# A transformer layer on eight cores: the second stage's transposes in rounds of two tiles by four feature blocks, evicted 128x256, and the reciprocal right behind the statistics

## The chip, the cores and the metric

The kernel runs on the 8 cores of one Trainium2 chip. Each core computes one element of the batch of eight, and no data passes between cores. The metric is the device time in microseconds (us) of the slowest core.

## The reference

```python
def _layernorm(x): return (x - mean(x)) / sqrt(var(x) + 1e-5)      # over the last axis

def attn(x, Wqkv, bqkv, Wout, bout):
    q, k, v = split(einsum('btd,de->bte', x, Wqkv) + bqkv, 3)
    q = q / norm(q); k = k / norm(k)
    kv = sum(k * v, axis=-2, keepdims=True)                         # over the 4096 tokens
    return einsum('btd,de->bte', q * kv, Wout) + bout

def ffn(x, g1, b1l, w1, b1, g2, b2l, w2, b2):
    h = layer_norm(x) * g1 + b1l
    h = gelu(einsum('bsd,hd->bsh', h, ternary_quant(w1)) + b1)
    h = layer_norm(h) * g2 + b2l
    return einsum('bsh,dh->bsd', h, ternary_quant(w2)) + b2

x = x + attn(_layernorm(x), ...)     # x: 8 x 4096 x 1024
x = x + ffn(_layernorm(x), ...)      # hidden size 4096
```

`ternary_quant` rounds each weight times a scale (one over the mean of the magnitudes) to -1, 0 or 1 and divides by the scale.

## The kernel before, in words

The 4096 tokens of a core are 32 tiles of 128 (NT = 32), in 8 groups of four (NG = 8). There are three stages. The first makes keys and values and their sum over the tokens (to some 285 us). The second, which the change touches, makes the queries, the attention output, the residual x2 and the normalized, transposed input of the feed-forward part (some 285 to 580 us). The third is the feed-forward part (the rest).

Every engine has its own instruction list, written out by hand, and the engines meet only through semaphores. In the second stage the lists are loops over a slot for each tile t = 4s + i, with i from 0 to 3.

- **TensorE** (lines 766 to 777), in slot t: `attn(s, i)`, 16 matmuls of 512 columns into one of the two buffers `patt` (L750); then `q_mm(s + 1, 2i)` and `q_mm(s + 1, 2i + 1)`, 8 matmuls each, the queries of the next group (L695), to which I refer as the even and the odd q; then `z_transposes(t - 1)`, 8 transposes of 128 columns into `zps`, one PSUM bank (L721). `attn(s, i)` of a slot with i = 0 also has `query_norms(s)` in it (L729), which waits until GpSimd has added up the squares of that group. The last group has no queries to make for a next one; sums over the columns of the quantized weights stand there instead (L708). The transposes of tile 31 come behind chunk m = 2 of the third stage.
- **VectorE** (lines 999 to 1019), in slot t: for i = 0 the reciprocal of the query norms (L1003); `residual` (L988, from `patt`); two clips of quantized weight halves (L968); `stats` of the new x2 (L853 to L856); `z_evac(t - 1)` (L976), eight tensor_scalar instructions from `zps` to `z1T`, which apply gain and bias of a feature block; `rstd` (L861, L863), which waits for ScalarE's square root; a third clip. `z_evac(31)` comes behind chunk m = 2 of the third stage.
- **ScalarE** (lines 562 to 587), in slot t: the odd q chunk of slot t - 1 (a copy, L533, and a square, L537); the square root for tile t - 1 (L434); the store of x2; one weight half rounded (L515); `z1_norm(t - 1)` (L548), which writes the normalized tile to one of two halves of `z1`; the norms' square root for i = 0 (L577); a second weight half; the even q chunk of slot t; a third weight half. `z1_norm(t)` waits for `rsd`, which L863 raises, and from t = 2 on for the transposes of tile t - 2.
- **GpSimd** (lines 397 to 403), in slot t: `xb(t + 1)`, which adds the output bias to the input tile of the next slot (L378, 128x1024), and two `norm_add` (L390, or L387 for the first), each behind the square of a q chunk.
- **SyncE** loads the input tiles, four ahead.

`zps` has one buffer: the transposes wait on `zev` until the eviction before them is through. Other waits that matter are x2d (a `patt` buffer is free again), r2d and q2d (a rounded half is there, its buffer is free), and y1_mm's wait for `zev` of its group in the third stage.

Of the kernel before, what the change touches and what calls it, by code (L numbers as in the profile page):

```python
# [17 lines left out]
D = 1024  # L18
# [29 lines left out]
def build_program(T):  # L48
    NT = T // 128
# [27 lines left out]
    z1T = sb("z1T", [128, 8 * T], BF16)  # L77
# [221 lines left out]
    with es, nc.Block() as block:  # L299
# [126 lines left out]
        def _(sc):  # L426
# [114 lines left out]
            def z1_norm(t):  # L541
                st = stA[:, (t % 4) * 16:(t % 4 + 1) * 16]
                sc.wait_ge(rsd.h, NT + t + 1)
                if t == 0:
                    sc.wait_ge(knd.h, NT)
                if t >= 2:
                    sc.wait_ge(zpm.h, t - 1)
                z1d.inc(sc.activation(out=z1[:, (t % 2) * D:(t % 2 + 1) * D],  # L548
                                      in_=xslot(NT + t), func=AF.Identity,
                                      scale=st[:, 15:16], bias=st[:, 13:14]))  # L550
# [72 lines left out]
        def _(te):  # L623
# [88 lines left out]
                if r1 == 32:  # L712
                    csm.inc(mm)

            def z_transposes(t):
                te.wait_ge(z1d.h, t + 1)
                if t >= 1:
                    te.wait_ge(zev.h, t)
                zs = z1[:, (t % 2) * D:(t % 2 + 1) * D]
                for c in range(8):  # L720
                    mm = te.transpose(out=zps[:, c * 128:(c + 1) * 128],  # L721
                                      in_=zs[:, c * 128:(c + 1) * 128],
                                      identity=identb[:, :])
                zpm.inc(mm)

            def query_norms(s):
# [39 lines left out]
            for t in range(NT):  # L766
                s, i = t // 4, t % 4
                if t == NT - 1:
                    column_sums(24, 32)
                attn(s, i)  # L770
                if s + 1 < NG:
                    q_mm(s + 1, 2 * i)
                    q_mm(s + 1, 2 * i + 1)
                elif t < NT - 1:
                    column_sums(8 * i, 8 * i + 8)
                if t >= 1:
                    z_transposes(t - 1)


            def y1_mm(g, m):  # L780
# [32 lines left out]
            for g in range(NG):  # L813
                for m in range(32):
                    y1_mm(g, m)
                    if g == 0 and m == 2:
                        z_transposes(NT - 1)
                    if g == 0 and m == 8:
                        te.wait_ge(x2d.h, NT)
                        te.wait_ge(sell.h, 16)  # L820
                        for part in range(2):
                            for hh in range(2):
                                mm = te.matmul(out=y2p[1 - part][:, hh * 512:(hh + 1) * 512],
                                               lhsT=selb[0:4, part * 128:(part + 1) * 128],
                                               rhs=rowsb[0:4, hh * 512:(hh + 1) * 512],
                                               start=True, stop=True)
                            bcm.inc(mm)
                y2_mm(g, 0)
                te.wait_ge(aqd.h, 32 * g + 32)
                te.wait_ge(asd.h, 32 * g + 32)  # L830
                for i in range(4):
                    te.matmul(out=mis[:, 24 + i:25 + i],
                              lhsT=accs[:, (g % 2) * 512 + i * 128:(g % 2) * 512 + (i + 1) * 128],
                              rhs=onesf[:, 0:1], start=True, stop=True)
                    mm = te.matmul(out=mis[:, 28 + i:29 + i],
                                   lhsT=accq[:, (g % 2) * 512 + i * 128:(g % 2) * 512 + (i + 1) * 128],
                                   rhs=onesf[:, 0:1], start=True, stop=True)
                smm.inc(mm)
                for i in range(1, 4):
                    y2_mm(g, i)  # L840

        @block.vector
        def _(dv):
# [126 lines left out]
                                         scalar1=1.0, scalar2=-1.0, op0=ALU.min,  # L970
                                         op1=ALU.max, saturate=False))

            def z_evac(t):
                dv.wait_ge(zpm.h, t + 1)
                for c in range(8):
                    last = dv.tensor_scalar(  # L976
                        out=z1T[:, c * T + t * 128:c * T + (t + 1) * 128],
                        in0=zps[:, c * 128:(c + 1) * 128],
                        scalar1=cols[:, C_G1 + c:C_G1 + c + 1],
                        scalar2=cols[:, C_B1L + c:C_B1L + c + 1],  # L980
                        op0=ALU.mult, op1=ALU.add)
                zev.inc(last)
# [15 lines left out]
                                     in1=cols[:, C_BQ:C_BQ + 8], op=ALU.mult))  # L998
            for t in range(NT):
                s, i = t // 4, t % 4  # L1000
                if i == 0:
                    dv.wait_ge(qns.h, s + 1)
                    dv.reciprocal(out=qst[:, (s % 2) * 8 + 4:(s % 2) * 8 + 8],  # L1003
# [8 lines left out]
                for h in halves[t][:2]:  # L1012
                    clip2(h)
                stats(NT + t)
                if t >= 1:
                    z_evac(t - 1)
                rstd(NT + t)
                for h in halves[t][2:]:
                    clip2(h)


            def h4_chunk(g, m):
# [30 lines left out]
            for g in range(NG):  # L1053
                for m in range(32):
                    h4_chunk(g, m)
                    if g == 0 and m == 2:
                        z_evac(NT - 1)
                    if g == 0 and m == 9:
                        dv.wait_ge(bcm.h, 1)
                        cbd.inc(dv.tensor_scalar(out=cs2b[:, :], in0=y2p[1][:, :],  # L1060
# [69 lines left out]
```

## Time and profile before

| what | value |
|---|---|
| time, median of 2 runs | 1537.29 us (1510.67 and 1563.91) |
| time of the profiled execution | 1501.45 us |
| its span on the slowest core (core 2) | 1499.9 us |
| spans of the eight cores | 1491.1 to 1499.9 us |
| mean granted TensorE clock of the cores | 0.986 to 0.989 |
| TensorE matmuls busy | 1436.6 us, 96% of the span |
| VectorE / ScalarE / GpSimd busy | 64% / 49% / 50% |
| L976, 128x128 eviction, x256 | 67.2 us, 338 ns each |

The profiled execution is one run of the program on the slowest of its cores; 1.55 us of its time lie around the span. An engine's busy share is an average over all three stages. The granted clock is given as a part of TensorE's full speed. Durations in a row are those of the instruction (or of the run of equal instructions that the row merges, as x8), idle time before it stands in square brackets with what ended it. Consecutive instructions of one engine overlap a little, so the time from one start to the next is shorter than the duration.

### The profile page before, as it was taken

Reading aid. Unit: us, or ns where it says so; the run is one execution under the profiler, and the core shown is the slowest. Engines: PE = TensorE matmul, PEld = TensorE weight load, DVE = VectorE, ACT = ScalarE, POOL = GpSimd, SP = SyncE. Lnnn points to the kernel's source line nnn. Section 1 sums busy time; section 2 is a strip of 40 time slices with the busy share of each in tenths; the row PEclk is TensorE's granted clock in tenths of the full one; section 3 lists DMA queues with packets and bytes.
Section 4 is the critical chain, followed back from the end, with each engine's and each line's share of the span. In section 5 each row is a group of like instructions: output and inputs, shape, how many; then the busy total and the mean of one; then the engine's idle time right before and its main releaser. Section 6 shows DMA issues by size and latency. Waiting matters only on the chain.

```text
span 1499.9 us, 22687 instructions; the slowest of 8 cores (1491.1 to 1499.9 us)
## 1 busy us (share of the span) xinstructions
PE 1436.6 (96%) x6948; PEld 660.4 (44%) x6948; DVE 962.6 (64%) x1536; ACT 737.0 (49%) x1142; POOL 751.5 (50%) x453
## 2 busy tenths in 40 slices
PE   5899889989999898999999999999999999999998
PEld 2444344434444443444444444444444444444443
DVE  3687679738979886852942942952952952962961
ACT  2376768567777764622721721731731730730730
POOL 2234233366565552751951961960960970970870
PEclk9999999999999999999999999999999999999999
DMA  9599999647677662002002002002002002002001
GB/s 186 142 267 263 288 271 297 189 134 242 211 235 218 221 197 99 2 34 80 1 29 85 1 29 84 1 29 84 2 27 86 1 19 89 6 15 87 12 14 44
DMA packets 53121, 162.01 MB, mean 108 GB/s; under 512 B 6149, under 2 KB 6153, under 8 KB 53001
## 3 DMA queue, kind: packets, MB, share of 16 engines
q10 hardware_dynamic: 29810, 84.53, 18.4%
q1 hardware_dynamic: 18584, 67.65, 13.5%
q0 software_dynamic: 4608, 8.39, 3.6%
q8 instruction: 58, 0.95, 0.3%
q14 instruction: 61, 0.50, 0.1%
HBM read 135.37 MB, written 33.55 MB: 113 GB/s over the span
## 4 chain that ended last, share of the span: by engine, by line
PE 77%; DMA 9%; DVE 5%; ACT 3%; DVEq 2%; issue 2%; POOL 1%; ACTq 1%; POOLq 0%; SPq 0%
PE y1p L791 30%; PE y2p L807 29%; DMA wst<-w1t 6%; PE kvps L650 6%; PE patt L750 4%; PE q0ps L695 2%; PE q1ps L695 2%; DMA wkv<-wqkv 2%; DVE z1T L976 1%; DVE xr L988 1%; DVEq L855 1%; DVEq L992 1%; DMA xr<-x 1%; PE zps L721 1%; DMA wst<-w2t 1%
## 5 line engine op out<-in xcount | busy, mean ns | idle before, releaser
L791 PE MATMUL y1p<-z1T,w1q 128*128 128x512 bf16 x2048 | 457.8, 381 | 5.2 <-ACT h4r L607 5.2
L417 POOL TENSOR_TENSOR accq<-accq,sqb 128x512 f32<-128x512 f32 x248 | 421.5, 1700 | 51.3 <-ACT sqb L595 18.7
L807 PE MATMUL y2p<-w2q,h4T 128*128 128x512 fp8e4 x2048 | 444.6, 379 | 0.0
L607 ACT ACTIVATE h4r<-y1p,cols_sb,mc 128x512 bf16<-128x512 f32 x256 | 197.1, 770 | 331.6 <-PE y1p L791 323.5
L1029 DVE TENSOR_SCALAR h4T<-h4r,cols_sb 128x512 bf16<-128x512 bf16 x256 | 296.0, 1156 | 53.0 <-ACT h4r L607 52.8
L791 PEld LDWEIGHTS y1p<-z1T,w1q 128*128 128x128 fp8e4 x2048 | 195.3, 98 | 265.6 <-issue 46.2
L807 PEld LDWEIGHTS y2p<-w2q,h4T 128*128 128x128 bf16 x2048 | 200.4, 98 | 239.9
L650 PE MATMUL kvps<-wkv,z1T 128*128 128x512 bf16 x1024 | 233.7, 388 | 0.0
L595 ACT ACTIVATE sqb<-h4r 128x512 f32<-128x512 bf16 x256 | 160.6, 627 | 86.1 <-POOL accq L417 85.8
L1049 DVE SCALAR_TENSOR_TENSOR x2r<-y2p,sB,x2r 128x1024 f32<-128x1024 f32 x32 | 41.1, 1284 | 233.3 <-PE y2p L807 232.8
L414 POOL COPY accq<-sqb 128x512 f32<-128x512 f32 x8 | 7.0, 877 | 347.9 <-ACT sqb L595 347.9
L352 POOL TENSOR_TENSOR acc<-acc,vb 128x1024 f32<-128x1024 f32 x32 | 75.8, 2369 | 201.8 <-DVE vb L905 201.8
L1038 DVE TENSOR_TENSOR accs<-accs,h4r 128x512 f32<-128x512 f32 x248 | 168.4, 679 | 0.0
L650 PEld LDWEIGHTS kvps<-wkv,z1T 128*128 128x128 bf16 x1024 | 100.8, 100 | 119.0 <-issue 10.1
L750 PE MATMUL patt<-wout_sb,qT 128*128 128x512 bf16 x512 | 117.4, 380 | 1.1 <-ACT sq L537 1.1
L390 POOL TENSOR_TENSOR nacc<-nacc,sq 128x512 f32<-128x512 f32 x56 | 71.0, 1268 | 70.4 <-ACT sq L537 69.7
L455 ACT ACTIVATE wst<-wst 128x1024 f32<-128x1024 f32 x64 | 67.1, 1049 | 36.9 <-DMA wst<-w1t 28.6
L378 POOL TENSOR_TENSOR xr<-xr,boutb 128x1024 f32<-128x1024 f32 x32 | 80.2, 2507 | 1.0 <-DMA xr<-x 1.0
L515 ACT ACTIVATE r<-wst,cst,mc 128x512 int8<-128x512 f32 x88 | 71.3, 810 | 7.7 <-DVE w2q L968 5.4
L422 POOL TENSOR_TENSOR x2r<-x2r,beta2b 128x1024 f32<-128x1024 f32 x32 | 74.0, 2344 | 0.0
L750 PEld LDWEIGHTS patt<-wout_sb,qT 128*128 128x128 bf16 x512 | 48.9, 99 | 53.3 <-issue 2.0
L976 DVE TENSOR_SCALAR z1T<-zps,cols_sb 128x128 bf16<-128x128 bf16 x256 | 67.2, 338 | 5.1 <-PE zps L721 4.5
(102 smaller groups left out, 1143.1 us busy)
## 6 DMA issues: line engine op xcount, KB each, us to landing
xr<-x SPq DMA_DIRECT2D x64, 512.0 KB, 5.4
wst<-w1t ACTq DMA_DIRECT2D x52, 512.0 KB, 7.0
wst<-w2t ACTq DMA_DIRECT2D x32, 512.0 KB, 5.9
x2scr<-xr ACTq DMA_DIRECT2D x32, 512.0 KB, 3.7
wst<-w2t ACTq DMA_DIRECT2D x64, 256.0 KB, 4.0
x2r<-x2scr SPq DMA_DIRECT2D x32, 512.0 KB, 3.3
out<-x2r SPq DMA_DIRECT2D x32, 512.0 KB, 2.6
wst<-w1t ACTq DMA_DIRECT2D x24, 256.0 KB, 4.4
```

The source lines that it names most:

```text
L352: acd.inc(gp.tensor_tensor(out=acc[:, :], in0=acc[:, :], in1=vb[:, :], op=ALU.add))
L378: xbd.inc(gp.tensor_tensor(out=xslot(n), in0=xslot(n), in1=boutb[:, :], op=ALU.add))
L417: aqd.inc(gp.tensor_tensor(out=a, in0=a, in1=b, op=ALU.add))
L595: sqd.inc(sc.activation(out=sqb[:, (m % 2) * 512:(m % 2 + 1) * 512], in_=h4r[:, (m % 4) * 512:(m % 4 + 1) * 512], func=AF.Square))
L607: gld.inc(sc.activation(out=h4r[:, (m % 4) * 512:(m % 4 + 1) * 512], in_=y1p[m % 2][:, :], func=AF.Gelu, scale=mc[:, 0:1], bias=cols[:, C_ ...
L650: mm = te.matmul(out=ps[:, hh * 512:(hh + 1) * 512], lhsT=z1T[:, c * T + j * 128:c * T + (j + 1) * 128], rhs=wkv[:, w0:w0 + 512], start=(c ...
L750: mm = te.matmul(out=patt[t % 2][:, hh * 512:(hh + 1) * 512], lhsT=qblock(s, c, i), rhs=wout[:, c * D + hh * 512:c * D + (hh + 1) * 512], ...
L791: mm = te.matmul(out=y1p[m % 2][:, :], lhsT=w1q[:, c * H + m * 128:c * H + (m + 1) * 128], rhs=z1T[:, c * T + g * 512:c * T + (g + 1) * 51 ...
L807: mm = te.matmul(out=y2p[t % 2][:, hh * 512:(hh + 1) * 512], lhsT=h4T[:, m * 512 + i * 128:m * 512 + (i + 1) * 128], rhs=w2q[:, m * D + hh ...
L976: last = dv.tensor_scalar(out=z1T[:, c * T + t * 128:c * T + (t + 1) * 128], in0=zps[:, c * 128:(c + 1) * 128], scalar1=cols[:, C_G1 + c:C ...
L1029: h4d.inc(dv.tensor_scalar(out=h4T[:, m * 512:(m + 1) * 512], in0=hr, scalar1=cols[:, C_G2 + m:C_G2 + m + 1], scalar2=None, op0=ALU.mult))
L1038: asd.inc(dv.tensor_tensor(out=a, in0=a, in1=hr, op=ALU.add))
```

## The change

The transposes are no longer made tile by tile but in rounds. Round n works on the pair of tiles 2(n // 2) and 2(n // 2) + 1 and on four of the eight feature blocks: blocks 0 to 3 if n is even, 4 to 7 if it is odd. It is 8 transposes, as before, which put both tiles of a block side by side in `zps`, and four evictions of 128x256 instead of eight of 128x128. There are 32 rounds, as there were 32 tiles.

On TensorE a round with n even stands at the end of slot n + 2 (even slots), a round with n odd behind `attn` and ahead of the two q of slot n + 2 (odd slots). Rounds 30 and 31 stand behind chunks m = 2 and m = 4 of the third stage. On VectorE the eviction of round t - 3 stands at the head of slot t, ahead of the norms' reciprocal and `residual`, and `rstd` follows `stats` with nothing in between. Round 29 is evicted behind the last slot, rounds 30 and 31 behind chunks 2 and 4 of the third stage. `z1_norm(t)` waits for both rounds of the pair before its own.

```diff
 z1_norm:
                 if t >= 2:
-                    sc.wait_ge(zpm.h, t - 1)
+                    sc.wait_ge(zpm.h, 2 * (t // 2))
 TensorE:
-            def z_transposes(t):
-                te.wait_ge(z1d.h, t + 1)
-                if t >= 1:
-                    te.wait_ge(zev.h, t)
-                zs = z1[:, (t % 2) * D:(t % 2 + 1) * D]
-                for c in range(8):
-                    mm = te.transpose(out=zps[:, c * 128:(c + 1) * 128],
-                                      in_=zs[:, c * 128:(c + 1) * 128],
-                                      identity=identb[:, :])
+            def z_round(n):
+                te.wait_ge(z1d.h, 2 * (n // 2) + 2)
+                if n >= 1:
+                    te.wait_ge(zev.h, n)
+                for c in range(4):
+                    d = (4 * (n % 2) + c) * 128
+                    for i in range(2):
+                        mm = te.transpose(out=zps[:, c * 256 + i * 128:c * 256 + (i + 1) * 128],
+                                          in_=z1[:, i * D + d:i * D + d + 128],
+                                          identity=identb[:, :])
                 zpm.inc(mm)
...
                 attn(s, i)
+                if t >= 3 and t % 2 == 1:
+                    z_round(t - 2)
                 if s + 1 < NG:
                     q_mm(s + 1, 2 * i)
                     q_mm(s + 1, 2 * i + 1)
                 elif t < NT - 1:
                     column_sums(8 * i, 8 * i + 8)
-                if t >= 1:
-                    z_transposes(t - 1)
+                if t >= 2 and t % 2 == 0:
+                    z_round(t - 2)
...
-                    if g == 0 and m == 2:
-                        z_transposes(NT - 1)
+                    if g == 0 and m in (2, 4):
+                        z_round(NT - 3 + m // 2)
 VectorE:
-            def z_evac(t):
-                dv.wait_ge(zpm.h, t + 1)
-                for c in range(8):
+            def z_evac(n):
+                dv.wait_ge(zpm.h, n + 1)
+                for c in range(4 * (n % 2), 4 * (n % 2) + 4):
+                    o = c * T + (n // 2) * 256
                     last = dv.tensor_scalar(
-                        out=z1T[:, c * T + t * 128:c * T + (t + 1) * 128],
-                        in0=zps[:, c * 128:(c + 1) * 128],
+                        out=z1T[:, o:o + 256],
+                        in0=zps[:, (c % 4) * 256:(c % 4 + 1) * 256],
...
             for t in range(NT):
                 s, i = t // 4, t % 4
+                if t >= 3:
+                    z_evac(t - 3)
                 if i == 0:
                     dv.wait_ge(qns.h, s + 1)
...
                 stats(NT + t)
-                if t >= 1:
-                    z_evac(t - 1)
                 rstd(NT + t)
                 for h in halves[t][2:]:
                     clip2(h)
+            z_evac(NT - 3)
...
-                    if g == 0 and m == 2:
-                        z_evac(NT - 1)
+                    if g == 0 and m in (2, 4):
+                        z_evac(NT - 3 + m // 2)
```

## Rows read from the trace of the kernel before

**Rows 1.** Waits of TensorE in the second stage: total us, times, longest us

```profile
PE zps L721 <- ACT z L548: 5.3, 5, 1.5
PE mis L729 <- POOL nacc L390: 5.0, 4, 1.6
```

**Rows 2.** Timeline of TensorE: start us, us; first slot, quiet slots, slot with norms, last

```profile
323.64 3.62 PE L750 MATMUL patt<-wout_sb,qT 128*128 128x512 bf16 x16
...
428.93 3.62 PE L750 MATMUL patt<-wout_sb,qT 128*128 128x512 bf16 x16
432.38 1.89 PE L695 MATMUL q0ps<-z1T,wq 128*128 128x512 bf16 x8
...
435.84 0.61 PE L721 MATMUL zps<-identb,z 128*128 128x128 bf16 x8
...
443.64 3.19 PE L750 MATMUL patt<-wout_sb,qT 128*128 128x512 bf16 x14
446.70 1.02 PE L729 MATMUL mis<-onesf,nacc 128*128 128x1 f32 x8
...
451.91 3.62 PE L750 MATMUL patt<-wout_sb,qT 128*128 128x512 bf16 x16
...
542.65 3.19 PE L750 MATMUL patt<-wout_sb,qT 128*128 128x512 bf16 x14
```

**Rows 3.** Timeline of VectorE over one quiet slot

```profile
425.37 1.28 DVE L988 SCALAR_TENSOR_TENSOR xr<-patt,qst,xr 128x1024 f32<-128x1024 f32 x1 [0.72 <-PE patt L750]
426.82 0.76 DVE L968 TENSOR_SCALAR w2q<-r 128x512 fp8e4<-128x512 int8 x2 [0.16 <-issue]
...
428.85 0.21 DVE L856 BATCH_NORM_AGGREGATE stA<-stA 128x2 f32<-128x12 f32 x1
429.20 2.11 DVE L976 TENSOR_SCALAR z1T<-zps,cols_sb 128x128 bf16<-128x128 bf16 x8
431.22 0.16 DVE L861 RECIPROCAL stA<-stA 128x1 f32<-128x1 f32 x1
431.46 0.41 DVE L863 SCALAR_TENSOR_TENSOR stA<-stA 128x1 f32<-128x1 f32 x1
431.79 0.41 DVE L968 TENSOR_SCALAR w2q<-r 128x512 fp8e4<-128x512 int8 x1
```

**Rows 4.** Timeline of ScalarE and GpSimd beside that slot

```profile
427.07 0.78 ACT L533 ACTIVATE qT<-q0ps,kvc 128x512 bf16<-128x512 f32 x1 [0.68 <-PE q0ps L695]
...
429.03 0.77 ACT L533 ACTIVATE qT<-q1ps,kvc 128x512 bf16<-128x512 f32 x1
...
429.69 0.69 ACT L537 ACTIVATE sq<-q1ps,cols_sb 128x512 f32<-128x512 f32 x1
...
430.26 0.30 ACT L434 ACTIVATE stA<-stA,cst 128x1 f32<-128x1 f32 x1
...
430.58 1.27 POOL L390 TENSOR_TENSOR nacc<-nacc,sq 128x512 f32<-128x512 f32 x1 [0.68 <-ACT sq L537]
...
431.81 2.62 POOL L378 TENSOR_TENSOR xr<-xr,boutb 128x1024 f32<-128x1024 f32 x1
432.02 1.24 ACT L548 ACTIVATE z<-xr,stA 128x1024 bf16<-128x1024 f32 x1 [0.76 <-DVE stA L863]
...
433.17 0.80 ACT L515 ACTIVATE r<-wst,cst,mc 128x512 int8<-128x512 f32 x1
```

**Rows 5.** Timeline of GpSimd and VectorE in a slot that is late

```profile
504.43 2.35 POOL L378 TENSOR_TENSOR xr<-xr,boutb 128x1024 f32<-128x1024 f32 x1
504.53 2.26 DVE L863 SCALAR_TENSOR_TENSOR stA<-stA 128x1 f32<-128x1 f32 x1
```

**Rows 6.** Timeline of TensorE behind two waits close together (slot 12)

```profile
415.99 2.84 PE L695 MATMUL q0ps<-z1T,wq 128*128 128x512 bf16 x8
```

**Rows 7.** Timeline of ScalarE at the end of the second stage

```profile
579.08 1.24 ACT L548 ACTIVATE z<-xr,stA 128x1024 bf16<-128x1024 f32 x1 [2.08 <-DVE stA L863]
```

**Rows 8.** The first stage's eviction of transposes: duration ns min/median/max, first and last start

```profile
L880 DVE COPY z1T<-tps x32: 681/692/693, 25.2 to 272.5; 128x1024 bf16<-128x1024 bf16 x32
```

## The prediction

> **What bounds the kernel now.** The page puts TensorE's matmuls at 96% of the span, so I looked first at where the second stage keeps TensorE waiting. The waits view of that stretch shows two waits only [rows 1]: the transposes for ScalarE's normalized tile, 5.3 us in 5 waits, and the norm matmuls for GpSimd's sum of squares, 5.0 us. The timeline of TensorE then gives the pitch. From 428.93 to 443.64 two slots take 14.71 us, 7.35 each: `attn` 3.45, each q 1.73, transposes 0.44. A slot with the norms takes 8.27 (443.64 to 451.91). Slots 1 to 27 begin at 323.64 and end at 542.65 [rows 2]: 219.0 us, where 27 x 7.35 + 6 x 0.92 makes 204.0. So all waits and what follows them cost 15.0 us, and that is the most the stage could give back.
>
> Why does TensorE wait at all? VectorE is nearly full. In the quiet slot [rows 3] residual to clips is 1.45, residual to the end of the statistics 3.69, the eviction 2.0 (8 times 0.25 from start to start), reciprocal, bias and third clip some 0.9. A second thing stretches it: the small instruction L863, usually 0.16, took 2.26 in a late slot and ended at 506.79, with GpSimd's L378, which ran from 504.43 to 506.78 [rows 5]. In the quiet slot it took 0.41 and ended at 431.87, where GpSimd's `norm_add` ended at 431.85 [rows 3, 4]. I read that as one engine holding off the other: L863 and the clips do not run while GpSimd's tensor_tensor runs.
>
> **The change, part by part.**
>
> *Width of the eviction.* An instruction costs 0.25 from start to start for 128 columns. What do another 128 cost? The residual, 1.28 for 1024, against 0.16 for the one-element reciprocal [rows 3] makes 1.1 ns per column; the copy of 1024 bf16 columns out of PSUM took 692 ns in all [rows 8], so less (0.692 - 0.338) / 896 = 0.4 ns. A third bound is nothing. The 0.338 of the page for 128 columns is near to 0.2 fixed plus the first rate, so I take 0.13 more: 0.38 each, 1.53 for a round instead of 2.0 for a tile. Bounds: 1.0 (four times 0.25) and 1.6, by which Z below would be 0.5 less or 0.1 more, the sum -8 or +1. This takes 0.47 us of VectorE from each of 32 evictions. The Trainium skill's page "VectorE: DVE Perf Modes", in "The perf-mode tier table (the rule you actually need)", allows tensor_scalar out of PSUM up to twice the basic rate. No row of tensor_scalar here shows it. By it a round would be some 1.3 us (an estimate from that page), and the time some 3 us less.
>
> *TensorE.* The same 256 transposes, 0.44 us per eight; nothing gained or lost by itself.
>
> *The reciprocal moved behind the statistics.* It looks as if the chain to `z1_norm` became 2.0 us shorter. But `rstd` waits for ScalarE's square root, which is queued behind the odd q chunk of the same slot. Call the start of that chunk a. Then, by [rows 4], the square root starts at a + 1.23, `norm_add` at a + 1.55 and it ends at a + 2.82. The reciprocal could come at a + 1.6, L863 at a + 1.85, and there `norm_add` holds it to a + 2.84. That is where it ends today, too (429.03 + 2.84). So `z1_norm` starts at a + 2.99 before and after, and the eviction's 2.0 us, which today lie in this gap (429.20 to 431.22), were free. After the change the gap is idle. Between ends: if nothing held L863, the chain would be 0.8 shorter.
>
> *The eviction at the head of the slot.* It now comes behind the third clip, at a + 3.10, and its 1.53 us stand in front of `residual` (a + 4.63), and, in odd slots, in front of TensorE's `z_round`, which follows `attn` and waits for this eviction (zev). With 0.2 for the tail and the semaphore it starts at Z = a + 4.8, counted from the slot's start. Without a wait it would be 3.45. Behind it are queued both q of the slot, and all that follows.
>
> How large is a? The odd q ends 6.91 into an even slot and ScalarE can read 0.31 later (427.07, where the even q ended at 426.76, 5.18 behind 421.58) [rows 2, 4]. So a is at least -0.13 in an odd slot, Z at least 4.67, and each odd slot loses 1.2 us or more. ScalarE's order makes it worse. In an odd slot `z1_norm` now waits for the round just made (zpm), Z + 0.7. Behind it stand z1 1.15, a half 0.70, the even q chunk 1.23, a half 0.70: 3.78. So the odd chunk starts at Z + 4.5, and the slot is Z + 3.9 long: a = 0.6 in the even slot. There `residual` starts at 5.2, not 3.79; the third half waits for the first clip (q2d, 5.2 + 1.45 + 0.5 = 7.2), and a = 7.9 - 7.35 = 0.55 in the next odd slot. Z = 5.35, TensorE waits 1.9. This repeats. In a slot with norms `norm_add` ends at 0.6 + 2.82 = 3.4, where the norm matmuls start at 3.06 today (446.70): 0.45 with the semaphore; the slot is longer, a is 0.07 behind it, and the odd slot loses 1.4.
>
> Sum: odd slots 3 to 27 are 13, six of them behind a slot with norms: 7 x 1.9 + 6 x (1.4 + 0.45) = 24.4 us of waiting, against the 15.0 of today. GpSimd's L378 begins at a + 2.8, behind the point where L863 is through, and ends at a + 5.4, ahead of the clips at a + 6.1. So the 2.3 us stalls of [rows 5] go; their place is taken by a wait in every odd slot. +9.4.
>
> *The clock.* Behind two waits close together the even q took 2.84 instead of 1.89 [rows 6], the granted clock being at its lower level, 1.2 GHz; both q together cost some 1.9 more. TensorE did so twice in these slots, and stayed at 2.4 GHz behind single waits of up to 1.5. A wait of 1.9 with transposes behind it may drop it. I put a drop in four of the 13 odd slots, each less 0.3 that the next slot gives back (the odd q chunk then comes earlier against ScalarE's order): 4 x 1.6, +6; the ends are 0 and 13 x 1.6 = 21. The two of today are in the 15.0 and none is in the 24.4.
>
> *The end of the stage.* For tile 31 no q chunk stands in front of the square root. There the eviction really leaves the chain: `z1_norm(31)`, which waited 2.08 [rows 7], starts some 1.5 earlier, and with it the first Gelu. -1.5. Rounds 30 and 31 then take 0.5 less than eight narrow evictions each and more than the one that was there; VectorE waits for Gelu at that point, which hides them. The same holds for the SyncE loads behind zpm >= 32, which start some 2 us later and are needed at chunk 8. The wait of `z1_norm` in odd slots also delays a reload of an input slot by some 3 us; it is used more than a slot later.
>
> Sum: 9.4 + 6 - 1.5 = +14. 1501.45 + 14 = 1515.5 for an execution like the profiled one. The two timed runs are higher than it (1510.67 and 1563.91, median 1537.29), so that the time itself is less certain than the difference. On the lower run the same 14 makes 1524.7; I give 1525.
>
> **The rivals.**
>
> *A clip is caught.* In an even slot the second clip starts at 0.6 + 4.63 + 1.79 = 7.0, and the even `norm_add` at 5.49 + 1.56 = 7.05: a tie. If GpSimd comes first, the clip waits 1.27, the statistics end at 5.2 + 3.69 + 1.27 = 10.15, L863 would come 0.7 later at 10.85, behind the odd `norm_add`'s end at 7.9 + 2.82 = 10.7, and runs into L378, as in [rows 5], until 13.05. Then Z = 7.7, and each odd slot loses 4.2 instead of 1.9, with the clock drop of [rows 6] on top. 2.3 x 13 = 30 without it, and up to 13 x 4 = 55 with it. That is slower by over 2%: 1555 to 1580. For it: the tie. Against it: a dropped clock delays q and makes a 0.3 smaller, which lets the clip through. It decides from a = 0.6 on.
>
> *The chain really gets shorter.* If L863 can slip in ahead of `norm_add`, or ScalarE comes to the square root early, the third clip is through at about a + 2.0 and the eviction has 1.1 us more. Then Z is about 3.6, VectorE has 0.47 us more in a slot, and most of the 15.0 us go: -12, and -1.5 at the end: 1497 by 1510.67. For it: 256 columns in one instruction pay the fixed part once instead of twice. The Trainium skill's page "VectorE: DVE Perf Modes", in "The TRN2 errata — SBUF-src ops pay a fixed extra latency per instruction", has the same as a rule: many small tiles pay for each, wide ones once. Against it: [rows 4] put `norm_add` 0.3 ahead of L863. It decides where L863 starts before a + 1.55.
>
> *Nothing visible.* The waits move from norms and late tiles to the odd slots, clock drops stay at two: +5 or less, 1515.
>
> **How the numbers follow.** The forecast (waits in each odd slot, +5 to +22) 0.55; nothing visible, -3 to +5, 0.13; the clip caught, over +22, 0.20; the chain shorter, 0.12. A measurement of this kernel can tell about 2% from no change, some 30 us. Faster by that is nearly excluded, since 15.0 + 5 is all there is: 0.02. Slower by over 2% takes most of the caught clip: 0.17. Within 2%: 0.81. The range goes from 1497 (the shorter chain) to 1575 (the caught clip with drops, or the higher level of the two runs).
>
> **What would show it.** Right: TensorE waits with the transposes for VectorE's eviction in each odd slot, 1.2 to 2 us, 13 times, and a slot pair takes 16 to 17 us; VectorE is idle 1 to 1.6 us before L861, released by ScalarE; `residual` of even slots starts 5.2 into its slot; L863 still ends with `norm_add`; the eviction of 256 columns lasts 0.47. Wrong: pairs of 14.7 us (the shorter chain), or L863 or a clip of 2 us in each pair (the caught clip). An eviction well under 0.45 would mis-size Z. It would be all wrong if TensorE waited at another place, such as q for ScalarE's squares.

## The result, and the profile after the change

The changed kernel takes 1512.24 us (median of 22 runs) against 1507.24 for the kernel before (21 runs): ratio 1.0039, 95% interval 1.0021 to 1.0057. Of 1507.24 that is +5.9 us (3.2 to 8.6). In some executions of every kernel the cores of one die or of both show a lower granted clock and take longer; the medians in us include them, the ratios and their intervals leave them out. The forecast was +14: the direction was right, the size more than twice too large. The 1525 of the prediction also stood on 1510.67 for the kernel before, 3.4 above the 1507.24 found here. The change is within 2%, the case that got 0.81.

The waits view of TensorE for the second stage of the profiled execution (core 3, 319 to 574 us) answers to [rows 1]:

```profile
PE zps L722 <- DVE z1T L980: 16.5, 14, 1.4
PE mis L730 <- POOL nacc L390: 6.3, 8, 3.7
```

The five waits for ScalarE's tile are gone. In their place the transposes wait 14 times for VectorE's eviction. The wait of 3.7 belongs to slot 0, where the kernel before has it too, ahead of the stretch of [rows 1]. The windows view over slots 3 to 27 (1052 matmuls in both) shows what this costs. Columns: stretch, its length, then busy time of TensorE's matmuls, weight loads, VectorE, ScalarE and GpSimd with their instructions, granted clock, share and GB/s of DMA. After:

```profile
341.42:551.21 209.79, 192.19 (x1052) 93.41 (x1050) 155.02 (x333) 153.42 (x232) 123.34 (x75) 1.00 0.69 220
```

and before:

```profile
338.35:542.65 204.30, 194.04 (x1052) 94.81 (x1050) 178.04 (x432) 154.09 (x232) 121.69 (x76) 0.98 0.73 227
```

VectorE works 23 us less, and the stretch is 5.5 us longer. TensorE is idle for 209.79 - 192.19 = 17.6 us instead of 10.3, and the granted clock was 1.00 throughout: there is no drop to 1.2 GHz left, where before there were two.

Where VectorE's 23 us come from stands in the view by lines (minimum, median, maximum in ns):

```profile
L866 DVE SCALAR_TENSOR_TENSOR stA<-stA x64: 159/160/965, 10.5 to 587.6; 128x1 f32<-128x1 f32 x64
...
L980 DVE TENSOR_SCALAR z1T<-zps,cols_sb x128: 390/398/411, 344.7 to 601.8; 128x256 bf16<-128x256 bf16 x128
```

An eviction of 256 columns takes 0.398 us where one of 128 took 0.339 (four of them 1.36 against 2.11 for eight [rows 3]), and L866, which reached 2270 ns before [rows 5 show one of 2.26], never passes 0.97.

The timeline of one odd slot (slot 15, which starts at 441.79) answers to [rows 3, 4] and shows the whole new chain:

```profile
441.79 3.62 PE L751 MATMUL patt<-wout_sb,qT 128*128 128x512 bf16 x16
...
442.25 0.77 ACT L533 ACTIVATE qT<-q1ps,kvc 128x512 bf16<-128x512 f32 x1
...
443.49 0.30 ACT L434 ACTIVATE stA<-stA,cst 128x1 f32<-128x1 f32 x1
443.81 1.27 POOL L390 TENSOR_TENSOR nacc<-nacc,sq 128x512 f32<-128x512 f32 x1 [0.68 <-ACT sq L537]
443.89 0.16 DVE L864 RECIPROCAL stA<-stA 128x1 f32<-128x1 f32 x1 [0.81 <-ACT stA L434]
444.13 0.96 DVE L866 SCALAR_TENSOR_TENSOR stA<-stA 128x1 f32<-128x1 f32 x1
...
445.01 0.41 DVE L971 TENSOR_SCALAR w2q<-r 128x512 fp8e4<-128x512 int8 x1
445.04 2.60 POOL L378 TENSOR_TENSOR xr<-xr,boutb 128x1024 f32<-128x1024 f32 x1
445.35 1.35 DVE L980 TENSOR_SCALAR z1T<-zps,cols_sb 128x256 bf16<-128x256 bf16 x4
446.63 1.27 DVE L992 SCALAR_TENSOR_TENSOR xr<-patt,qst,xr 128x1024 f32<-128x1024 f32 x1
...
446.85 0.61 PE L722 MATMUL zps<-identb,z 128*128 128x128 bf16 x8 [1.44 <-DVE z1T L980]
...
447.56 1.24 ACT L548 ACTIVATE z<-xr,stA 128x1024 bf16<-128x1024 f32 x1 [2.59 <-PE zps L722]
```

Read it from the odd q chunk (442.25, this is a = 0.46). VectorE is idle 0.81 and then waits for the square root. L866 ends at 445.09 with GpSimd's `norm_add` (445.08), a + 2.84. The eviction starts at a + 3.10 and TensorE's round 1.50 later, 1.61 later in the slot than without a wait. ScalarE's `z1_norm` waits for that round. The end of the stage, from the same view: ScalarE's last `z1_norm`, whose wait for the statistics was 2.08 in [rows 7], and TensorE's wait of `y1` for the first Gelu:

```profile
587.93 1.24 ACT L548 ACTIVATE z<-xr,stA 128x1024 bf16<-128x1024 f32 x1 [0.66 <-DVE stA L866]
...
591.40 1.92 PE L794 MATMUL y1p<-z1T,w1q 128*128 128x512 bf16 x5 [3.74 <-ACT h4r L607]
```

### The profile page after: what moved, and what is told of

Read it like the earlier page. It is cut to its first block, busy times and chain, and to the rows that moved or that the text cites. A ratio compares the mean times of both kernels' runs of the same rounds, so it can differ in the third digit from the quotient of the medians.

```text
span 1510.2 us, 22559 instructions; the slowest of 8 cores (1498.4 to 1510.2 us)
## 1 busy us (share of the span) xinstructions
PE 1439.5 (95%) x6948; PEld 661.2 (44%) x6948; DVE 937.7 (62%) x1408; ACT 735.9 (49%) x1142; POOL 752.9 (50%) x453
## 3 DMA queue, kind: packets, MB, share of 16 engines
q1 hardware_dynamic: 18584, 67.65, 13.3%
## 4 chain that ended last, share of the span: by engine, by line
PE 67%; DMA 13%; issue 5%; ACT 5%; DVE 5%; DVEq 2%; ACTq 2%; POOL 1%; POOLq 0%; SPq 0%
PE y1p L794 30%; PE y2p L810 29%; DMA wst<-w1t 6%; DMA wst<-w2t 5%; PE kvps L650 2%; DMA wkv<-wqkv 2%; ACT sq L537 1%; ACT r L515 1%; DVE z1T L980 1%; ACT qT L533 1%; ACTq L506 1%; PE patt L751 1%; DVEq L858 1%; DVE w2q L971 1%; PE zps L722 1%
## 5 line engine op out<-in xcount | busy, mean ns | idle before, releaser
L650 PEld LDWEIGHTS kvps<-wkv,z1T 128*128 128x128 bf16 x1024 | 101.1, 100 | 118.8 <-issue 10.3
L378 POOL TENSOR_TENSOR xr<-xr,boutb 128x1024 f32<-128x1024 f32 x32 | 82.4, 2575 | 1.2 <-DMA xr<-x 1.2
L548 ACT ACTIVATE z<-xr,stA 128x1024 bf16<-128x1024 f32 x32 | 39.7, 1240 | 60.3 <-PE zps L722 47.8
```

The source lines that it names most:

```text
L378: xbd.inc(gp.tensor_tensor(out=xslot(n), in0=xslot(n), in1=boutb[:, :], op=ALU.add))
L650: mm = te.matmul(out=ps[:, hh * 512:(hh + 1) * 512], lhsT=z1T[:, c * T + j * 128:c * T + (j + 1) * 128], rhs=wkv[:, w0:w0 + 512], start=(c ...
```

## The experiments

The theory at the start: the loss is the wait in the odd slots; it comes from where the eviction was put (at the head of a slot, behind a chain that `norm_add` holds), ScalarE feeds it back, and the wider eviction is what keeps it small. Rivals: the place doesn't matter and the reciprocal does, or the width brings nothing. As a measure beside the time I use the distance from the first `attn` of the stage to the last, as mean over the 8 cores: 260.8 us for the kernel before, 269.6 for the changed one. Ratios are always to the kernel before.

### The eviction back in the gap, rounds and width kept

```diff
 VectorE, on the changed kernel:
-                if t >= 3:
-                    z_evac(t - 3)
...
                 stats(NT + t)
+                if t >= 2:
+                    z_evac(t - 2)
                 rstd(NT + t)
...
-            z_evac(NT - 3)
```

> The changed kernel with the eviction moved back into the gap: round t - 2 is evicted in slot t between the statistics and the reciprocal; rounds of two tiles and 128x256 stay. If the loss is made by the eviction's place: no wait of the transposes for VectorE is left (the eviction ends 1.5 us into the next slot, attn at 3.45), the wait at the norms stays at 0.4, 1.3 us are lost again at the end of the stage: 16 us less than the changed kernel, ratio to the kernel before 0.993. If the loss is made by the rounds of two tiles themselves (the normalization of a pair waits for both rounds, ScalarE is late): transposes wait for ScalarE, or the norms wait for over 1 us, and the ratio is 1.000 or more.

Measured: 1499.73 us, 0.9922 (0.9878 to 0.9967); once more 1498.54, 0.9925 (0.9902 to 0.9948). Distance 253.5, the second time 252.0, which also shows how far one profiled execution of a kernel can be from the next. In the waits of TensorE in the stage (core 6, the slowest) none for an eviction is left, only those for the norms, of which 3.7 is slot 0's:

```profile
PE mis L730 <- POOL nacc L390: 8.5, 8, 3.7
```

> The kernel of the eviction in the gap once more, beside its variants: ratio to the kernel before 0.992 within 0.003.

So this is the fastest version, and the place of the eviction costs 16 to 18 of the 269.6 us. Between `stats` and `rstd` VectorE has nothing else to do, because the square root comes only at a + 1.24.

### Narrow evictions, at the head and in the gap

```diff
 z_evac, on the changed kernel:
-                    last = dv.tensor_scalar(
-                        out=z1T[:, o:o + 256],
-                        in0=zps[:, (c % 4) * 256:(c % 4 + 1) * 256],
+                    for j in range(2):
+                        last = dv.tensor_scalar(
+                            out=z1T[:, o + j * 128:o + (j + 1) * 128],
+                            in0=zps[:, (c % 4) * 256 + j * 128:(c % 4) * 256 + (j + 1) * 128],
...
```

At the head:

> The changed kernel with the same rounds evicted by eight instructions of 128x128 instead of four of 128x256, at the same place. By my theory the eviction's length counts in full in odd slots, and again through the third half and the odd q chunk: 0.7 us more in slots behind norms, 1.3 in the others: 14 us more than the changed kernel, ratio to the kernel before 1.013. If VectorE's idle time in front of the reciprocal (0.6 to 1.5 us a slot) takes it up: no more than 3 us, ratio 1.004 to 1.006.

In the gap (this edit and the one before together):

> The eviction in the gap, by eight instructions of 128x128 instead of four of 128x256: the fourth corner of place and width. The statistics end 3.7 us behind the residual; 2.0 more us end before GpSimd's sum (2.8 behind the odd q chunk's start) lets L866 go. If the gap hides the eviction whatever its width: 0 to 3 us more than with the wide one, ratio to the kernel before 0.992 to 0.995, and no wait of the transposes for VectorE. If the wide instruction itself is what makes the version in the gap faster than the kernel before: some 10 us more, ratio 0.999.

Measured at the head: 1.0270 (1.0183 to 1.0357), a wide interval, since the ratio rests on two executions only (1557.21 and 1551.27); distance 303.3. In the gap: 1515.73, 1.0039 (1.0025 to 1.0053), distance 266.6. Both missed what was expected, and both on the same side.

| ratio to before | at the head | in the gap |
|---|---|---|
| 8 x 128x128 | 1.0270 | 1.0039 |
| 4 x 128x256 | 1.0039 | 0.9922 |

The narrow one in the gap tests the prediction's sentence that the eviction there is free. It is not. The timeline of VectorE and GpSimd with narrow evictions in the gap (core 0), two slots:

```profile
415.61 0.16 DVE L866 SCALAR_TENSOR_TENSOR stA<-stA 128x1 f32<-128x1 f32 x1
415.62 2.36 POOL L378 TENSOR_TENSOR xr<-xr,boutb 128x1024 f32<-128x1024 f32 x1
415.71 2.56 DVE L971 TENSOR_SCALAR w2q<-r 128x512 fp8e4<-128x512 int8 x1
...
421.78 2.09 DVE L981 TENSOR_SCALAR z1T<-zps,cols_sb 128x128 bf16<-128x128 bf16 x8
422.57 1.27 POOL L390 TENSOR_TENSOR nacc<-nacc,sq 128x512 f32<-128x512 f32 x1 [0.67 <-ACT sq L537]
423.79 0.15 DVE L864 RECIPROCAL stA<-stA 128x1 f32<-128x1 f32 x1
423.80 2.35 POOL L378 TENSOR_TENSOR xr<-xr,boutb 128x1024 f32<-128x1024 f32 x1
...
424.02 2.14 DVE L866 SCALAR_TENSOR_TENSOR stA<-stA 128x1 f32<-128x1 f32 x1
```

In the first slot the third clip meets L378 and is held for 2.56. In the second the eviction ends at 423.87, `norm_add` at 423.84 and L378 starts at once. L866 comes 0.2 too late for the hole between the two and is held for the length of L378. A wide eviction would have ended 0.7 earlier. The counts over the stage say the same: L866 took more than 1.5 us 5 to 9 times on each core with narrow evictions in the gap, and at most once with wide ones (the same instruction in the kernel before, L863: 4 to 7 times). TensorE's waits for the norms are 14.2 us on core 0, against 8.5 in the wide version. So the gap carries a round as long as L866 is in place before L378, and 0.7 us more of eviction cost 13 to 15 us of distance. At the head the same 0.7 us cost 33.7. There the timeline (core 3) shows this in a plain slot pair:

```profile
424.15 1.26 POOL L390 TENSOR_TENSOR nacc<-nacc,sq 128x512 f32<-128x512 f32 x1 [1.08 <-ACT sq L537]
424.23 1.80 DVE L971 TENSOR_SCALAR w2q<-r 128x512 fp8e4<-128x512 int8 x2 [0.16 <-issue]
...
425.79 0.82 ACT L515 ACTIVATE r<-wst,cst,mc 128x512 int8<-128x512 f32 x1 [1.84 <-DVE w2q L971]
...
426.52 0.76 ACT L533 ACTIVATE qT<-q1ps,kvc 128x512 bf16<-128x512 f32 x1
...
431.83 0.61 PE L722 MATMUL zps<-identb,z 128*128 128x128 bf16 x8 [3.77 <-DVE z1T L981]
```

The first clip comes just behind the start of the even `norm_add` and is held: the two clips take 1.80 instead of 0.76. ScalarE's third half waits 1.84 for them, and the odd q chunk behind it starts 2.08 into its slot (424.44) instead of 0.46. L866 is not pushed into L378 here; it takes 0.95. Six of the seven plain odd slots wait 3.77 in this way on each core (on core 3 five of them), where the changed kernel has some 1.4. The odd slots behind norms wait 1.82 instead of 1.08, which is the 0.7 itself. The chain that the prediction described for its rival, the second clip caught and L866 run into L378, stands in one slot of core 3 and on no other core:

```profile
462.49 1.83 DVE L971 TENSOR_SCALAR w2q<-r 128x512 fp8e4<-128x512 int8 x2 [0.16 <-issue]
...
466.53 2.32 DVE L866 SCALAR_TENSOR_TENSOR stA<-stA 128x1 f32<-128x1 f32 x1
...
471.35 1.01 PE L722 MATMUL zps<-identb,z 128*128 128x128 bf16 x8 [5.05 <-DVE z1T L981]
```

The transposes behind that wait take 1.01 instead of 0.61: the clock granted from 470 to 476 us was 0.50, 1.2 GHz. Over the stage (338 to 600 us) it was 0.94, so that part of the 33.7 is clock.

### The reciprocal moved in the kernel before

The kernel before with `rstd` and the third clip directly behind `stats`, and `z_evac(t - 1)` behind the clip:

```diff
                 stats(NT + t)
-                if t >= 1:
-                    z_evac(t - 1)
                 rstd(NT + t)
                 for h in halves[t][2:]:
                     clip2(h)
+                if t >= 1:
+                    z_evac(t - 1)
```

> The kernel before with one part of the change alone: rstd right behind the statistics, the eviction of eight 128x128 behind the third clip. If the eviction was free in the gap before (my theory): the normalized tile is not a bit earlier (L548 still some 3.0 us behind the odd q chunk's start, since L863 still ends with GpSimd's sum), VectorE waits 1.4 us in front of the reciprocal, and VectorE's loop (clip, half, q chunk, held L863, clip, eviction 2.0) is 7.8 us against a slot of 7.35, so 0.4 a slot once the slack is used up: 9 to 15 us of waits in place of the 15 of today, ratio 0.998 to 1.003. If moving the reciprocal shortens the way to the normalized tile by the eviction's 2.0 us: the 5 waits of the transposes for ScalarE go, ratio 0.994.

Measured: 1541.14, 1.0177 (1.0122 to 1.0232), distance 292.3. The expected size was far too small. The waits of the engines in the stage (core 7):

```profile
PE mis L729 <- POOL nacc L390: 22.7, 8, 3.7
ACT r L515 <- DVE w2q L968: 18.1, 14, 2.2
...
PE zps L721 <- DVE z1T L976: 7.8, 7, 1.5
```

The norms wait 2.71 us in each slot that has them but slot 0. The narrow eviction behind the clip pushes `residual` and the next clips into `norm_add`, and ScalarE's halves then wait for the clips, 18.1 us in all, with the q chunks behind them. One such place in its timeline:

```profile
460.06 1.26 POOL L390 TENSOR_TENSOR nacc<-nacc,sq 128x512 f32<-128x512 f32 x1 [0.98 <-ACT sq L537]
460.23 1.71 DVE L968 TENSOR_SCALAR w2q<-r 128x512 fp8e4<-128x512 int8 x2 [0.16 <-issue]
```

So an eviction behind the third clip is costly without rounds too. Taken apart in this order, the change is: rounds, narrow and in the gap, +0.4%; their move to the head, +2.3%; the width, -2.3%. A loss and a gain of some 35 us each stand behind the 5.9; both rest on the version with the wide interval, so each is known to some 13 us either way. By distance they are 36.7 and 33.7. What the first step, the rounds, costs its 0.4% by was not settled.

### The round between the two q on TensorE

```diff
                 attn(s, i)
+                if s + 1 < NG:
+                    q_mm(s + 1, 2 * i)
                 if t >= 3 and t % 2 == 1:
                     z_round(t - 2)
                 if s + 1 < NG:
-                    q_mm(s + 1, 2 * i)
                     q_mm(s + 1, 2 * i + 1)
```

> The changed kernel with one edit: in odd slots the round of transposes stands behind the even q, not behind attn. Theory A (TensorE loses time only because the head-of-slot eviction, the end of the chain square root, held L866, clip, eviction, is 1.1 to 1.4 us later than attn's end): the even q covers 1.73 us, so the 14 waits of the transposes for VectorE vanish, about 17 us less than the changed kernel, ratio to the kernel before 0.992. Theory B (ScalarE's z1_norm waits in odd slots for the round that was just made, and the odd q chunk queued behind it delays the next square root): the round now comes later, the odd q chunk starts 2.3 us into the even slot instead of 0.6, and the transposes wait again, about 1 us each: 3 us less at most, ratio 1.001 or more, with waits at the norms of 1.5 us instead of 0.4.

Measured: 1527.45, 1.0102 (1.0059 to 1.0144), distance 282.4. With 1.7 us more in front of the round, TensorE should hardly wait for the eviction, and the kernel should be faster, if TensorE's order were the whole matter. It is slower. The waits of ScalarE and TensorE on its slowest core:

```profile
ACT z L548 <- PE zps L722: 46.2, 14, 3.8
...
PE mis L730 <- POOL nacc L390: 16.6, 8, 3.7
...
PE zps L722 <- DVE z1T L981: 9.0, 6, 2.0
```

`z1_norm` waits for the later round, ScalarE's odd chunk and GpSimd's sum of squares come later behind it, and the norms wait 2.09 in six of seven places (0.37 in the changed kernel). The clock adds to it (last section).

### ScalarE's normalize behind the even q chunk

In odd slots `z1_norm(t - 1)` stands behind the even q chunk instead of ahead of it:

```diff
-                if t >= 1:
+                if t >= 1 and t % 2 == 0:
                     z1_norm(t - 1)
...
                     q_chunk(s + 1, 2 * i)
+                if t % 2 == 1:
+                    z1_norm(t - 1)
```

> The changed kernel with one edit on ScalarE: in odd slots the normalization of the even tile, which waits for the round just made, stands behind the even q chunk and no longer ahead of the second half. If ScalarE's order feeds back (my schedule): the third half and the odd q chunk then come 1.1 us later, 1.7 us into the even slot instead of 0.6; the norms wait 1.4 us instead of 0.4, the transposes 2.4 or more in slots not behind norms: 12 to 22 us more than the changed kernel, ratio to the kernel before 1.012 to 1.020. If ScalarE's standing still for the round (2.6 to 3.1 us in each odd slot) is idle time that costs something by itself: the waits shrink and the time falls by up to 5 us, ratio 1.000.

Measured: 1540.82, 1.0208 (1.0181 to 1.0234), distance 296.0, just above what was expected. The wait for the round isn't removed by a better place for it: the chain statistics, `z1_norm`, transposes, eviction is then later by the chunk, and the plain odd slots wait 2.0 to 3.2 us.

### The small instruction by tensor_scalar

The bias of the normalization (mean times reciprocal, negated) has two one-column tensors as inputs. tensor_scalar takes the second as its scalar and so reads one tensor:

```diff
-                rsd.inc(dv.scalar_tensor_tensor(out=st[:, 13:14], in0=st[:, 12:13],
-                                                scalar=-1.0, in1=st[:, 15:16],
-                                                op0=ALU.mult, op1=ALU.mult))
+                rsd.inc(dv.tensor_scalar(out=st[:, 13:14], in0=st[:, 12:13],
+                                         scalar1=st[:, 15:16], scalar2=-1.0,
+                                         op0=ALU.mult, op1=ALU.mult))
```

On the changed kernel:

> The changed kernel; the bias of the normalization (L866) is made by tensor_scalar with one tensor input, not by scalar_tensor_tensor with two; nothing else. If only an instruction with two tensor inputs out of SBUF (or a clip) is held while GpSimd adds: L866 takes 0.2 us, the normalization of tiles in even slots starts 0.8 us earlier (2.2 behind the odd q chunk instead of 3.0), but the third clip is then held in its place until GpSimd's sum ends, so the eviction and the waits of the transposes stay (1.1 to 1.4 us, 13 or 14 times): ratio to the kernel before 1.002 to 1.006. If what holds L866 is not GpSimd's instruction but something that ends with it by chance: the clip is not held either, the eviction starts 1 us earlier and the waits nearly go, ratio 0.994. If tensor_scalar is held just the same: no difference at all, L866 0.96 us.

On the kernel before:

> The kernel before with the same edit of the bias (L863). The waits for the normalized tile (5.3 us in 5 waits) came where L863 ran into GpSimd's L378 and took 2.2 us. If tensor_scalar is not held: these waits go, the clip behind it is held instead and delays only the residual: 3 to 8 us less, ratio 0.995 to 0.998. If it is held as well: 1.000.

On the fastest version:

> The eviction in the gap with the same edit of the bias. Its normalized tiles are early enough, and the norms wait for GpSimd, not for VectorE: no difference to the eviction in the gap, ratio 0.990 to 0.994, whichever way tensor_scalar behaves; only if late slots with L866 held by L378 still cost it something would it be up to 2 us less.

Measured: changed kernel 1518.93, 1.0045 (1.0027 to 1.0064), distance 269.2; kernel before 1503.83, 0.9950 (0.9931 to 0.9969), distance 254.7; fastest version 1500.62, 0.9935 (0.9914 to 0.9955). The instruction in the changed kernel, by lines:

```profile
L866 DVE TENSOR_SCALAR stA<-stA x64: 212/214/216, 10.8 to 591.5; 128x1 f32<-128x1 f32 x64
```

It is never held. But the third clip is held in its place, as the timeline of the same kernel shows:

```profile
441.44 1.26 POOL L390 TENSOR_TENSOR nacc<-nacc,sq 128x512 f32<-128x512 f32 x1 [0.67 <-ACT sq L537]
...
441.77 0.21 DVE L866 TENSOR_SCALAR stA<-stA 128x1 f32<-128x1 f32 x1
441.90 1.09 DVE L971 TENSOR_SCALAR w2q<-r 128x512 fp8e4<-128x512 int8 x1
442.13 1.24 ACT L548 ACTIVATE z<-xr,stA 128x1024 bf16<-128x1024 f32 x1
...
442.91 1.36 DVE L980 TENSOR_SCALAR z1T<-zps,cols_sb 128x256 bf16<-128x256 bf16 x4
```

`z1_norm` of that slot starts 0.69 behind `norm_add` instead of 1.43, the eviction 1.47 instead of 1.54: what waits for the clip gained nothing. In the kernel before the same line is worth 0.5%, since there the eviction stands ahead of it and only `z1_norm` behind it matters. It is never held there either; the third clip is, 7 to 11 times on a core, and TensorE's waits don't show it. TensorE's waits for the normalized tile [rows 1] are gone (core 2, the stage); three for the norms are left, the longest that of slot 0:

```profile
PE mis L729 <- POOL nacc L390: 6.9, 3, 3.7
```

This bounds what the rounds and the width bring by themselves. With the edit the kernel before is at 0.9950 and the fastest version at 0.9935, and the intervals overlap (distances 254.7 and 252.0). Once the small instruction is no longer held, the wide eviction in the gap shows no gain that is clear of the noise. With the counts above, this says that most of its 0.8% is the same gain as that of the one-line edit: the instruction stays out of the way of L378. The rounds with the wide eviction against plain tiles with it, both in the gap, were not compared.

### The gap, with the last slot and ScalarE's halves put in order

On the fastest version, the last slot's eviction went behind `rstd`, and in odd slots ScalarE's second half ahead of `z1_norm`, so that ScalarE has work while it waits for the round:

```diff
+                if t % 2 == 1:
+                    for h in halves[t][1:2]:
+                        round2(h)
                 if t >= 1:
                     z1_norm(t - 1)
...
-                for h in halves[t][1:2]:
-                    round2(h)
+                if t % 2 == 0:
+                    for h in halves[t][1:2]:
+                        round2(h)
```

> The eviction in the gap, with two small edits: in the last slot the eviction stands behind the reciprocal (as in the changed kernel), and ScalarE rounds its second half ahead of the normalization in odd slots, in the time in which it waits for the round. By my schedule the first gives back the 1.4 us at the end of the stage, the second starts the odd q chunk 0.1 us earlier in slots with norms, 7 x 0.1: 2 us less than the eviction in the gap, ratio to the kernel before 0.991. If the end of the stage is not on the path: no difference.

Measured: 1503.74, 0.9958 (0.9940 to 0.9975), no better than without it and rather slower. The half now waits for its own load (one of the waits of ScalarE, core 4):

```profile
ACT r L515 <- DMA wst<-w2t: 12.1, 13, 1.8
```

In the fastest version the same wait is 1.8 us in three places on that core. Whether this or the last slot's order is what costs was not told apart.

## Why the prediction was right in kind and too large in size

**The odd-slot wait: right.** The time alone doesn't tell it from "nothing visible" (up to +5, where the interval is 3.2 to 8.6); the waits do. The transposes wait for VectorE's eviction in each of the 13 odd slots, L866 ends with `norm_add`, `residual` of even slots starts at 4.96 into its slot (forecast 5.2), VectorE is idle 0.8 to 1.5 before the reciprocal. Behind a slot with norms the terms held: a = 0.10 (forecast 0.07), wait 1.25 (1.4), norms wait 0.49 from start to start (0.45).

**The eviction: mis-sized.** I took 0.38 per instruction and 1.53 + 0.2 to TensorE's start; the rows show 0.32 from start to start, 1.27 for four, and 1.50 to TensorE's start. The extra 128 columns cost 0.06 to 0.07 us where I put 0.13. The mistake was the row I leaned on: residual's 1.1 ns per column, though the copy out of PSUM [rows 8] showed 0.4. The Trainium skill's page "VectorE: DVE Perf Modes", section "The perf-mode tier table (the rule you actually need)", allows tensor_scalar out of PSUM up to twice the basic rate; by residual's 0.14 for 128 columns that is 0.07 (an estimate from that page), and this case's trace agrees with it. The prediction had worked out a round of some 1.3 by that page, close to the 1.27 measured, and kept 1.53 in its sum.

**a in plain slots: a little smaller.** 0.46 in slot 15 and less in others, against 0.55. Together with the eviction, the seven plain slots cost 1.33 to 1.61, 10.1 in all, where 7 x 1.9 = 13.3 stood. The six behind norms with their norms cost 7.46 + 2.98 = 10.4, where 6 x 1.85 = 11.1 stood. Sum 20.5 instead of 24.4.

**The clock: the step that failed.** Of the +14, +6 were for drops to 1.2 GHz behind four of the 13 waits. None came: the clock was 1.00 from 341 to 551 us, and the term is 0. It is the larger part of the error; the rest is the waits, 20.5 where 24.4 stood. As every wait was shorter than forecast by 0.15 to 0.6, this doesn't show what 1.9 would have done. Longer waits went either way: with ScalarE's normalize moved, of six waits of 2.32 or 2.33 on core 0 three were followed by transposes of 0.61 and three by transposes of 0.70 to 1.01 (granted 0.72 from 451 to 457 us).

**Left out.** Slot 1 has no transposes now (-0.4, my 204.0 should have been 203.5). Slots 28 and 29 wait too (the norms 0.5, the round 1.2), which I had not counted: 28.93 us for slots 28 to 31 instead of 27.22, +1.7.

**The end of the stage: right.** From the last `attn` to the second group of `y1` 11.26 instead of 12.69, -1.4 (forecast -1.5); that wait of `y1` for Gelu is 3.74.

Sum by the same steps: slots 1 to 27 are 224.05 long instead of 219.01, +5.0 (forecast +15.4: 3.9 less in waits, 6 in clock, 0.5 for slot 1), then +1.7 and -1.4: +5.3, and the time says +5.9. That they agree so well is in part luck. Slot 0, in which both kernels do the same, took 14.65 on the profiled core instead of 13.28, and the sum leaves it out. The profiled core of the kernel before was not a typical one: its stage was 262.7 where the 8 cores have 256.9 to 263.0. And by the mean over the cores the stage is 8.8 us longer, what follows it 1.4 shorter, and the first stage, which the change doesn't touch, 2.1 longer in the changed kernel's execution: +9.6 between these two executions, where the many give +5.9. So the terms are good to a few us, not to tenths.

**"The gap eviction was free": half right.** It is free in its own time, and yet narrow evictions there cost 13 to 15 us of distance against wide ones. The rival in which the chain gets shorter named the fixed part paid once instead of twice as its ground. The shorter round is real, 0.7 us, and it pays when the eviction stays in the gap: 0.9922 of 1510.67 is 1499, near the 1497 of that rival. But the road is another than it said: L866 gets ahead of L378, as the counts and the tensor_scalar runs show. The change moved the eviction to the head of a slot, and there the gain only paid for the move.

**The caught clip: near, but by another chain.** In slots 3 to 27 of the changed kernel it doesn't happen: the shorter eviction moved the tie at 7.0 away. With 0.7 us more per round a clip is caught in six of the seven plain slot pairs, but the first one and not the second, and the delay reaches TensorE through ScalarE's half and odd q chunk. The chain that the prediction gave, through L866 and L378, came once. Its time (1551 and 1557) lies at the lower edge of the rival's 1555 to 1580, with waits of 3.77 in the plain odd slots, where that chain had 4.2.

## What to carry to other kernels

Ask of each instruction of an engine that isn't the bound not how long it takes, but what waits behind it and which window on another engine it must reach: the same 0.7 us of VectorE per round were worth some 14 us of the stage in one place and 34 in another. When work is moved out of a gap, first name why the gap was there; here it was ScalarE's square root, which the move didn't bring forward. A price that the trace brackets from two kinds of rows should be taken from the kind that matches in memory and type (PSUM, bf16), not from the nearest in name.

## What the runs showed of the hardware

Which VectorE instructions GpSimd's tensor_tensor holds off is selective. Held: scalar_tensor_tensor with two one-column inputs in SBUF (0.16, up to 0.97 behind the rest of `norm_add` and 2.32 behind L378), and the int8 to fp8 clip (0.41, up to 2.56). Not held: the reciprocal (0.16), the eviction from PSUM (1.35 beside L378), `residual` with one input in PSUM (1.27), and tensor_scalar on the same column (212 to 216 ns in all 64). The Trainium skill's page "GPSIMD Engine Reference", section "1. Specifications", says that VectorE and GpSimd share SBUF interfaces and contend where the instruction of VectorE has two SBUF inputs or a 2-port mode. The runs agree for the instruction with two inputs and for its replacement by one with a single one; that the clip is in a 2-port mode was not tested.

The length of a wait alone doesn't say whether TensorE's clock falls. It stayed at 2.4 GHz behind 1.44 in the changed kernel, and even behind 3.16 with ScalarE's normalize moved (both q behind it took 1.89). It was at 1.2 GHz behind norm waits of 2.09 and 2.71 in other versions. With narrow evictions at the head, equal waits of 3.77 or 3.78 on core 3 were followed by transposes of 0.61 in one slot (431.83) and of 1.01 in another (548.91). The timelines of TensorE with the round between the two q (core 2):

```profile
425.11 1.45 PE L730 MATMUL mis<-onesf,nacc 128*128 128x1 f32 x8 [2.09 <-POOL nacc L390]
...
427.23 3.62 PE L695 MATMUL q0ps<-z1T,wq 128*128 128x512 bf16 x8
```

and with the normalize behind the even chunk (core 5):

```profile
423.92 0.61 PE L724 MATMUL zps<-identb,z 128*128 128x128 bf16 x8 [3.16 <-DVE z1T L982]
424.36 1.89 PE L697 MATMUL q0ps<-z1T,wq 128*128 128x512 bf16 x8
```

In the first, q0 takes 3.62, twice its 1.89; the granted clock from 425 to 433 us was 0.57, over the stage 0.94 (338 to 575 us). What separates the two places was not settled.
